# Moving the split of expert tiles ahead of the previous result, with PSUM banks dealt out anew

## The edit

The split of a tile (high half on ScalarE, low half on VectorE) is moved one place ahead in the order of its engine: after `hidden` (or `hi_part`) of the tile two before it, and ahead of `result` (or `weigh`) of the tile three before it. Layer two of the pairs alternates between the banks 4, 5 and 6, 7, by the parity of the tile, and waits for the result of the tile two before it. From the third single on, layer one goes round six banks (0, 1, 2, 3, 6, 7), and layer two of the singles alternates between the banks 4 and 5. On ScalarE and VectorE the loads of the singles' expert numbers are dealt out over other slots.

```diff
+        RING1 = (0, 1, 2, 3, 6, 7)
+        def bank1(j, k):
+            if isinstance(j, int) and j >= PAIRS + 2:
+                return RING1[(4 * (j - PAIRS - 2) + k) % 6]
+            return k
+        def bank2(j, u, h):
+            if isinstance(j, int) and j >= PAIRS:
+                return 6 if j == PAIRS else 5 - u % 2
+            return (6, 4)[u % 2] + h
...
-            staged(act, NT, [(split_once, 0), (hi_part, 1), (meta_copy, 0), (weigh, 2)],
-                   turn=RING, alike=PAIRS, second=[(hi_part, 1), (meta_copy, 0)], head=FIRST,
-                   then={FIRST - 3: lambda: singles(range(2)), FIRST - 2: lambda: singles(range(2, 4)),
+            staged(act, NT, [(hi_part, 2), (meta_copy, 1), (split_once, 0), (weigh, 3)],
+                   turn=RING, alike=PAIRS, head=FIRST,
+                   then={FIRST - 3: lambda: singles(range(1)), FIRST - 2: lambda: singles(range(1, 4)),
...
-                v.scalar_tensor_tensor(yv[:, h], ps[:, 4 + h, 0:C], y_scale[:, dyn(e)],
+                v.scalar_tensor_tensor(yv[:, h], ps[:, bank2(j, u, h), 0:C], y_scale[:, dyn(e)],
...
-            staged(dve, NT, [(split_later, 0), (hidden, 1), (result, 2)], turn=RING, alike=PAIRS, head=FIRST,
-                   second=[(lambda i, u: None, 0)],
+            def hidden_later(i, u):
+                if not early(RING * i + u, 1):
+                    hidden(i, u)
+            staged(dve, NT, [(hidden_later, 2), (split_later, 0), (result, 3)], turn=RING, alike=PAIRS, head=FIRST,
...
                 for k in range(4):
-                    if not early(j, 1):
+                    if isinstance(j, int) and j >= PAIRS + 2:
+                        m = 4 * (j - PAIRS - 2) + k
+                        if m >= 6:
+                            pe.wait_ge(hx_done, 4 * (PAIRS + 2) + m - 5)
+                        elif m < 4:
+                            pe.wait_ge(hx_done, 4 * (j - 1) + k + 1)
+                        else:
+                            pe.wait_ge(yv_done, granules(PAIRS + 1))
+                    elif not early(j, 1):
                         pe.wait_ge(hx_done, 4 * (j - 1) + k + 1)
...
-                                ins = t.matmul(ps[:, k, h * TS:h * TS + W].rearrange("p (a n) -> p a n", n=P), w,
+                                ins = t.matmul(ps[:, bank1(j, k), h * TS:h * TS + W].rearrange("p (a n) -> p a n", n=P), w,
...
                 if early(j, 1):
                     pe.wait_ge(wlo, NW)
+                elif early(j, 2):
                     pe.wait_ge(gate_steps, GS * NG)
                 else:
-                    pe.wait_ge(yv_done, granules(j))
+                    pe.wait_ge(yv_done, granules(j - 1))
...
-                        t.matmul(ps[:, 4 + h], hhi[u % 2][:, c, h * P:(h + 1) * P], both, start=(c == 0), stop=False)
+                        t.matmul(ps[:, bank2(j, u, h)], hhi[u % 2][:, c, h * P:(h + 1) * P], both, start=(c == 0), stop=False)
```

More of the change, by code:

```diff
@@ L1290, in y_part @@
                     dve.wait_ge(y_done, granules(j - 1) + h + 1)
-                v.scalar_tensor_tensor(yv[:, h], ps[:, 4 + h, 0:C], y_scale[:, dyn(e)],
+                v.scalar_tensor_tensor(yv[:, h], ps[:, bank2(j, u, h), 0:C], y_scale[:, dyn(e)],
                                        b2_sb[:, dyn(e)].rearrange("p a c -> p (a c)"), ALU.mult, ALU.add).then_inc(yu_done, 1)
                 dve.wait_ge(yu_done, n + 1)
-                v.scalar_tensor_tensor(yv[:, h], ps[:, 4 + h, C:2 * C], y_scale[:, dyn(e)], yv[:, h],
+                v.scalar_tensor_tensor(yv[:, h], ps[:, bank2(j, u, h), C:2 * C], y_scale[:, dyn(e)], yv[:, h],
                                        ALU.mult, ALU.add).then_inc(yv_done, 1)
@@ L1306, in scaled @@
                     v.scalar_tensor_tensor(
-                        hx[:, k, :, 0:W], ps[:, k].rearrange("p (h n) -> p h n", h=2)[:, :, 0:W], l1_scale[:, dyn(e)],
+                        hx[:, k, :, 0:W], ps[:, bank1(j, k)].rearrange("p (h n) -> p h n", h=2)[:, :, 0:W], l1_scale[:, dyn(e)],
                         b1s[:, dyn(e), 2 * k:2 * k + 2].rearrange("p a h -> p (a h)").unsqueeze(2).broadcast_to([P, 2, W]),
@@ L1390, in singles @@
                     expert_of(dve, "dve", PAIRS + j)
-            staged(dve, NT, [(split_later, 0), (hidden, 1), (result, 2)], turn=RING, alike=PAIRS, head=FIRST,
-                   second=[(lambda i, u: None, 0)],
-                   then={0: last_row_numbers, FIRST - 3: lambda: singles(range(2)),
-                         FIRST - 2: lambda: singles(range(2, 4)), FIRST - 1: lambda: singles(range(4, SINGLES))})
+            def hidden_later(i, u):
+                if not early(RING * i + u, 1):
+                    hidden(i, u)
+            staged(dve, NT, [(hidden_later, 2), (split_later, 0), (result, 3)], turn=RING, alike=PAIRS, head=FIRST,
+                   then={0: last_row_numbers, FIRST - 3: lambda: singles(range(1)),
+                         FIRST - 2: lambda: singles(range(1, 4)), FIRST - 1: lambda: singles(range(4, SINGLES))})
         @block.tensor
@@ L1631, in layer2 @@
                     for h in range(halves(j)):
-                        t.matmul(ps[:, 4 + h], hhi[u % 2][:, c, h * P:(h + 1) * P], both, start=(c == 0), stop=False)
+                        t.matmul(ps[:, bank2(j, u, h)], hhi[u % 2][:, c, h * P:(h + 1) * P], both, start=(c == 0), stop=False)
                     for h in range(halves(j)):
-                        ins = t.matmul(ps[:, 4 + h, C:2 * C], hlo[:, u % 2, c, h * P:(h + 1) * P], high,
+                        ins = t.matmul(ps[:, bank2(j, u, h), C:2 * C], hlo[:, u % 2, c, h * P:(h + 1) * P], high,
                                        start=False, stop=(c == HC - 1))
```

## What the kernel has to compute

```python
x = x + linear_attention(layernorm(x), Wq, bq, Wk, bk, Wv, bv)   # 8 heads, elu + 1
xf = layernorm(x)
gate_probs = softmax(xf @ gate_w.T)
topk_scores, topk_idx = top_k(gate_probs, 2)       # scores divided by their sum
h = relu(einsum('td,ehd->teh', xf, w1) + b1)
expert_out = einsum('teh,edh->ted', h, w2) + b2
x = x + einsum('ted,te->td', expert_out, combine)
```

## Baseline

| | |
|---|---|
| median of three runs | 602.8 us (600.91 to 603.16) |
| the profiled execution | 601.54 us, span 599.8 us |
| TensorE matmul busy | 545.4 us, 91% |
| VectorE busy | 465.4 us, 78% |
| ScalarE busy | 284.9 us, 48% |
| GpSimd busy | 184.6 us, 31% |
| chain that ended last | TensorE 71%, VectorE 19%, issue 4%, DMA 3% |
| layer one matmuls (line 1610) | 1872, 199.3 us busy |
| layer two matmuls (lines 1632 and 1634) | 1136, 283.9 us busy |

### One profiled run, no edit

The page is one execution under the profiler, slowest core; times in us unless marked ns, Lnnn a source line. Parts: engine busy times, 40 slices in busy tenths (PEclk is TensorE's granted clock), DMA queues, the critical chain, the costliest instruction groups (busy, mean ns, idle before and its releaser), DMA issues.

```text
span 599.8 us, 14305 instructions
## 1 busy us (share of the span) xinstructions
PE 545.4 (91%) x3907; PEld 416.2 (69%) x3908; DVE 465.4 (78%) x1277; ACT 284.9 (48%) x521; POOL 184.6 (31%) x162
## 2 busy tenths in 40 slices
PE   6999999587774889899999999999999999998992
PEld 5777777487773666676777777777777777775771
DVE  6899996899999678867787777768777777866671
ACT  3999899355354223344443434434433433433340
POOL 4000000007777763232232423233232423224222
PEclk9999999866766799999999999999999999999998
DMA  8957721767874956535353443536354452525210
GB/s 302 406 216 279 279 109 64 252 210 228 302 254 160 253 184 129 128 59 89 71 92 68 78 83 60 96 54 99 60 83 78 67 91 45 82 38 72 36 28 0
DMA packets 68489, 79.30 MB, mean 132 GB/s; under 512 B 42848, under 2 KB 54880, under 8 KB 66272
## 3 DMA queue, kind: packets, MB, share of 16 engines
q1 hardware_dynamic: 55152, 61.47, 34.7%
q0 software_dynamic: 13296, 17.32, 16.8%
HBM read 41.26 MB, written 29.11 MB: 117 GB/s over the span
## 4 chain that ended last, share of the span: by engine, by line
PE 71%; DVE 19%; issue 4%; DMA 3%; ACT 1%; DVEq 1%; POOL 0%; ACTq 0%; SPq 0%; POOLq 0%
PE ps L1610 27%; PE ps L1632 17%; PE ps L1634 9%; PE ps L1451 5%; PE ps L1459 5%; PE ps L1469 5%; DMA zin<-zsplit 2%; DVE bn_st L833 2%; DVE hx L1306 2%; PE ps L1431 2%; DVE x L1171 2%; DVE hlo L1313 1%; DVE ps L1157 1%; DVE newton L788 1%; DVE yv L1294 1%
## 5 line engine op out<-in xcount | busy, mean ns | idle before, releaser
L1610 PE MATMUL ps<-zin,w_split 128*128 128x256 f16 (+1 forms) x1872 | 199.3, 266 | 8.3 <-DMA zin<-zsplit 5.8
L1610 PEld LDWEIGHTS ps<-zin,w_split 128*128 x1872 | 172.6, 99 | 31.9 <-issue 11.6
L567 POOL DMA_INDIRECT out<-wkv_sb,meta x71 | 110.6, 1558 | 260.0 <-ACT wkv_sb L755 247.1
L1632 PE MATMUL ps<-w_split,hhi 128*128 x568 | 170.9, 379 | 3.6 <-DVE yv L1294 2.0
L734 ACT ACTIVATE hhi<-hx 128x512 f16<-128x512 f32 (+1 forms) x156 | 91.5, 591 | 132.1 <-DVE hx L1306 131.6
L1306 DVE SCALAR_TENSOR_TENSOR hx<-ps,l_scale,b_scaled 128x512 f32<-128x512 f32 (+1 forms) x156 | 106.2, 699 | 18.8 <-issue 9.8
L1634 PE MATMUL ps<-w_split,hlo 128*128 x568 | 113.0, 273 | 0.0
L548 POOL DMA_INDIRECT rows_by_expert<-rows,idx x64 | 67.2, 1050 | 145.8 <-ACT rows L673 124.1
L1313 DVE SCALAR_TENSOR_TENSOR hlo<-hx,hhi 128x512 f16<-128x512 f32 (+1 forms) x156 | 99.6, 639 | 6.4 <-ACT hhi L734 0.3
L1634 PEld LDWEIGHTS ps<-w_split,hlo 128*128 128x128 f16 x568 | 55.6, 98 | 61.0
L755 ACT ACTIVATE wkv_sb<-yv,meta 128x256 f32<-128x256 f32 x71 | 36.1, 508 | 105.0 <-DVE yv L1294 101.4
(11 more groups left out here) (189 smaller groups left out, 557.8 us busy)
## 6 DMA issues: line engine op xcount, KB each, us to landing
w_split<-w SPq DMA_DIRECT2D x14, 1024.0 KB, 8.4
rin<-rows_by_expert SPq DMA_DIRECT2D x32, 272.0 KB, 3.1
x_ring<-x SPq DMA_DIRECT2D x16, 512.0 KB, 4.9
q_transposed<-qt_ring SPq DMA_DIRECT2D x8, 512.0 KB, 3.0
qt_ring<-q_transposed SPq DMA_DIRECT2D x8, 512.0 KB, 5.5
out<-x SPq DMA_DIRECT2D x8, 512.0 KB, 6.5
rows_by_expert<-pad_rows SPq DMA_DIRECT2D x9, 272.0 KB, 10.1
w_stage<-w SPq DMA_DIRECT2D x2, 1024.0 KB, 7.4
```

What stands on the lines that cost most here:

```text
L567: g.indirect_dma_start(out=out, out_offset=bass.IndirectOffsetOnAxis(ap=meta[:, u, h, E:E + 1], axis=0), in_=y[:, u % 2, h], in_offset=Non ...
L1610: ins = t.matmul(ps[:, k, h * TS:h * TS + W].rearrange("p (a n) -> p a n", n=P), w, zin[:, u % 2, 0:halves(j), zz], start=(n == 0), stop=( ...
L1632: t.matmul(ps[:, 4 + h], hhi[u % 2][:, c, h * P:(h + 1) * P], both, start=(c == 0), stop=False)
```

## Expected

The prediction took TensorE to be the bound in the middle, with gains only from idle stretches at both ends. Its terms 3 + 3 + 2 made about 8 us of 602.8, so 595 us, with 590.5 to 600 expected.

## Timing with the edit

The changed kernel takes 588.44 us (median of six runs, 587.0 to 588.71); the kernel before, run beside it, 602.29 us. The profiled execution took 588.53 us, with a span of 586.7 us.

What follows compares the result with a forecast made beforehand.

Steps and rivals of the forecast that it cites:

- the first pairs: Early pair tiles: three waits on transposed rows make 2.6 us; with small ones beside them, 2 us counted as gain.
- the layers one of singles: Singles: three slow layers one, 2.84 us where rows were there in time; of 4.4 us, 3 counted as gain.
- waits on transposed rows in the singles: Singles: the split can follow the hidden part some 4 us sooner, so 3.1 us of waits go; 3 counted.
- the second pair of banks: Before the last layer two: removes a wait of 1.3 us, for which nothing was counted.
- the middle cannot gain: Expert layers, 330 to 400 us: TensorE busy for all 70 us, no matmul removed; only idle stretches at both ends can gain.
- the split no longer waits for the result of the tile before: VectorE and ScalarE: the next-but-one tile's split stands ahead of that result, so needn't wait for that tile's layer two.
- VectorE's own work would hold some of this back: Singles: VectorE's work per single is close behind, so only 3 of the 4.4 us of slow layers one counted.
- table work on VectorE: Early on: it competes on VectorE there, given as reason for counting 2 us of the early waits.
- the last scatter waits for the one before it to land in any case: End of kernel: the reason for counting nothing for the removed 1.3 us wait before the last layer two.

## Looking back

### Why the forecast had the way right and the size wrong

The forecast was 595 us with a range of 590.5 to 600; 588.44 us was measured. The way was right, and so was the mechanism: rows that come sooner, and a TensorE that no longer stands still for them. The sum of 8 us was too small. Two of its three terms were mis-sized: the first pairs (third to eighth tile), put at 2 us, gave 4.6, and the layers one of singles that took 4.2 to 4.5 us where others took 2.9, put at 3 us, gave 4.4. The third, 3 us of waits on transposed rows in the singles, came out at 3.1. And the second pair of banks, put at nothing, brings 1.4 to 2.3 us, which is not clear of the noise.

The main cause is the order of the splits. With both orders moved and the banks left as they were, the kernel took 591.52 us, 0.9807 of the kernel before, where the whole change makes 0.9769; with the banks alone it took 601.55 us, 0.9978, which is not clear of no change.

**That the middle cannot gain, since TensorE is busy throughout.** Right: the stretch from the first pairs' end to the first single took 250.56 us in both kernels. These are 24 pairs of 10.44 us; the 24 pair tiles that the forecast names are the ones in the loop, and the trace has 32 in all. No term of the sum hangs on the number.

**That the split no longer waits for the result of the tile before, and the 3.1 us of waits on transposed rows in the singles go.** Right: none is left. But the forecast took ScalarE and VectorE together, and the runs tell them apart. ScalarE rounded a tile only after it had weighed the result three tiles back, and VectorE, already past that result, stood idle until then: 46.5 us ahead of 37 low halves, a row that the page of before has. Of these, 29.2 us fell in the middle and cost nothing, as TensorE stayed busy there; 10.2 fell among the first pairs and 6.5 in the singles. With only ScalarE's order moved the kernel took 593.64 us (ratio 0.9841), this idle time fell to 1.0 us, and 1.3 us of waits on rows were left in the singles. With everything but VectorE's order it took 593.15 us (0.9856), with 1.9 us of them left. So ScalarE's rounding is worth some 9 us of the 13.9 (9.6 alone, 8.7 together with the banks), and VectorE's place, with the banks there, the other 5.

**That of 4.4 us by which three layers one of singles were slow, 3 would come back.** Mis-sized: all of it did. The seven layers one of the singles summed to 24.95 us before and 20.54 after. That a missing start ahead of time is enough to slow them, without rows that have just landed, was shown by a wait that let TensorE begin layer one only once its own layer two was complete: with the rows long there and the clock at its upper level, layer one took 4.3 us again, and the kernel 597.16 us. For the single after the longest wait in the kernel before (3.0 us, then 4.46 us of layer one) the granted clock between 553 and 558 us was 0.66, so there the clock was also down. That VectorE's own work would hold some of this back was not borne out: in the changed singles TensorE was busy for all of the 22 us from 545 to 567, VectorE for 18.4.

**That the first pairs give 2 us.** This is the largest miss: they gave 4.6, between 217 and 285 us of the kernel before. The three listed waits on transposed rows (2.6 us) were taken for nearly all there was. With the smaller ones the list has 4.1 us, and by the starts of layer one the six tiles took 5.6 us more than six undisturbed ones; a tile with a stop lost some 0.2 to 0.4 us beyond the listed wait. With both orders moved and the old banks the same stretch gained only 2.8 us, though from a third tile that began 0.9 us sooner (216.07 against 216.95): between 0.9 and 1.8 of the 4.6 hang on the banks. The forecast cut the term for table work on VectorE: after the change 1.0 us of loss was left here, 0.5 of it a wait for VectorE's hidden values, and how much of that is table work the runs don't tell.

**That the second pair of banks gives nothing.** Wrong in two places. The reason was that the last scatter waits for the one before it to land in any case. In the kernel before it did not: it began 4.07 us after the other (588.48 to 592.55), as soon as its rows were weighed. After the change it does wait for the landing and begins 3.52 us after the other (576.00 to 579.52), so the removed wait of 1.3 us ahead of the last layer two was worth 0.55. The other place is the first pairs. With the new order alone layer two waited 2.8 us for the result in five places, 1.5 of it there, partly since the result now stands behind the split; the new banks take these waits away. Between the orders alone and the whole change lie 2.3 us by the ratios (0.9807 less 0.9769 of 602.3), though the two intervals overlap, and 1.4 us by the spans of the profiled executions (588.1 and 586.7). Going round six banks in layer one adds nothing that can be measured: without it the kernel took 588.67 us.

By the trace the terms are 4.6 us for the first pairs, 3.1 for the waits in the singles, 4.4 for their slow layers one, 0.6 behind them and some 0.4 of small rests: 13.1 us between the two spans.

### What to carry to other kernels

Where the bounding engine waits only at the ends of a stage, measure the loss by the starts of its work against an undisturbed period, not by the waits that a view lists (here 5.6 us against 4.1). When a row says that an engine stood idle until another one had finished (here VectorE, 46.5 us until ScalarE had rounded), first see in which stages the bounding engine lost time by it, and then what stands ahead of the late instruction on that other engine. Two engines that each put preparation behind finishing hold each other up; here moving the one that comes first in the chain brought some 9 of 13.9 us. When a consumer is moved back in an engine's order, look whether its buffer now comes free too late: here a second pair of banks was worth 1.4 to 2.3 us, not clear of the noise.

### What the runs showed of the hardware

Layer one of a single, 48 matmuls of 128 columns, has two paces at the same granted clock of 1.00. It took 2.84 to 3.2 us (59 to 66 ns a matmul) where nothing held it back while the layer two before it still ran, and 4.2 to 4.4 us (about 89 ns) where a wait ended just ahead of it. For one of the slow ones, the last single of the kernel before (4.20 us), no wait is listed, but its rows, sent at 575.97 us, landed 2.5 us later, just before its start at 578.74. In the Trainium skill, "TensorE: Matmul & The Clock Gate", section "Back-to-back issue gap", a steady stream of weight loads and matmuls of 128 columns is put at about 81 ns a matmul and a single gap at about 56 ns. The two paces lie on either side of that 81 ns, the quicker one close to the 56. The wait alone moved the same code from one pace to the other. Which part of the engine sets the slower pace, the runs don't tell. A wait right ahead of these short matmuls thus cost more than its own length: some 1.4 us on top, also where the wait itself was 0.2 us.
